# Gate and up of a SwiGLU layer once for 1024 tokens, as 2x2 quarters with seven products

### What does this kernel compute?

```python
# x: (2, 4096, 4096); D_MODEL 4096, D_HIDDEN 11008, RANK 16
def _matmul_lora(x, w, a, b, scale=1.0):
    out = jnp.einsum('bsd,hd->bsh', x, w)
    out = out + jnp.einsum('bsr,hr->bsh', jnp.einsum('bsd,rd->bsr', x, a), b) * scale
    return out
gate = _matmul_lora(x, gate_w, gate_a, gate_b)
up = _matmul_lora(x, up_w, up_a, up_b)
hidden = jax.nn.silu(gate) * up
out = _matmul_lora(hidden, down_w, down_a, down_b)
...
x = x + _layernorm(_L0_attn_ref(_layernorm(x), ...))   # width-3 convolution 4096 -> 3072, block attention, projection
x = x + _layernorm(_L0_ffn_ref(_layernorm(x), ...))
```

### What does the change do?

Both halves of the tokens go through gate and up together. For a unit u (gate or up of 256 hidden features) the weights are four quarters (two halves of the 4096 inputs, two of the 256 features) and the tokens four quarters (two halves of the inputs, the two halves of 512 tokens). TensorE makes seven products of 16 matmuls each in place of eight, in two phases: three in phase one (M5, M2, M1), on sums of token quarters made once, and four in phase two (M6, M3, M4, M7), whose weights are sums and differences. VectorE makes all the weight sums and, from the seven banks, the four quarters of the result; ScalarE evacuates M5 and M2. The weights of two of the quarters are loaded twice per unit. The LoRA terms go in as four 32-row matmuls per unit on four row groups. `hidden` is stored in DRAM (`hid_d`) and loaded again for each half of down, in groups, into memory that gate and up have left. In down the LoRA product is spread over four column groups beside the first chunk, the transposes of a chunk come after two weight buffers of the next one, and the output rows of the first half are finished while down of the second half runs.

The diff, cut to its core:

```diff
+    hid_d = nc.dram_tensor("hid_d", [NT, 128, MCH * 512], BF16).ap()
...
-    def pe_up(pe, t):
-        c0 = t * N_HT
+    def pe_lora_a(pe, t):
         pe.wait_ge(S["gtc"], 16 * (t + 1))
         if t == 0:
+            pe.wait_ge(LS, 16)
             pe.wait_ge(S["ev"], NB * 8)
-            pe.wait_ge(LS, 16)
...
+        for kc in range(DC):
+            i = pe.matmul(B[3][32 * t:32 * t + 32, :], lora[:, kc * 32:(kc + 1) * 32], xln2[t][:, kc, :],
+                          start=(kc == 0), stop=(kc == DC - 1), tile_position=(0, 32 * t))
+        i.then_inc(S["xa"], 1)
+    def pe_phase1(pe, u, i):
+        n = 2 * u + i
+        pe.wait_ge(R1[n % R1_SLOTS], 16 * (n // R1_SLOTS + 1))
+        if i == 0:
+            if u == 0:
+                pe.wait_ge(S["sx"], 8)
+                pe.wait_ge(S["sy"], 2)
+            else:
+                pe.wait_ge(S["r5"], u)
+                pe.wait_ge(S["r2"], u)
+                pe.wait_ge(S["mb"], u)
+        w = raw1[n % R1_SLOTS]
+        for k in range(8):
+            m = pe.matmul(M5[:, :], w[:, k // 4, 1, (k % 4) * 128:(k % 4 + 1) * 128], sx5[:, 8 * i + k, :],
+                          start=(i == 0 and k == 0), stop=(i == 1 and k == 7))
+        if i == 1:
+            m.then_inc(S["m5"], 1)
+        for k in range(8):
+            m = pe.matmul(M2[:, :], w[:, k // 4, 0, (k % 4) * 128:(k % 4 + 1) * 128], sx2[:, 8 * i + k, :],
+                          start=(i == 0 and k == 0), stop=(i == 1 and k == 7))
+        if i == 1:
+            m.then_inc(S["m2"], 1)
+        pe.wait_ge(S["s1"], n + 1)
+        for k in range(8):
+            m = pe.matmul(M1[:, :], us1[n % U1_SLOTS][:, k // 4, (k % 4) * 128:(k % 4 + 1) * 128], sx1[:, 8 * i + k, :],
+                          start=(i == 0 and k == 0), stop=(i == 1 and k == 7))
+        m.then_inc(S["c1"], 1)
+    def pe_phase2(pe, u, i):
+        n = 4 * u + i
+        pe.wait_ge(S["s2"], 3 * (n + 1))
+        if i == 0:
+            if u == 0:
+                pe.wait_ge(S["sy"], 10)
+            else:
+                pe.wait_ge(S["f2"], u)
+        for bank, quad, rhs in ((M6, 3, xln2[1][:, 0:16, :]), (M3, 1, xln2[0][:, 0:16, :]),
+                                (M4, 0, xln2[1][:, 16:32, :]), (M7, 2, xln2[0][:, 16:32, :])):
+            for k in range(4):
+                m = pe.matmul(bank[:, :], u2(n, quad)[:, k * 128:(k + 1) * 128], rhs[:, 4 * i + k, :],
+                              start=(i == 0 and k == 0), stop=False)
+        if i == 3:
+            pe.wait_ge(R2[n % R2_SLOTS], 16 * (n // R2_SLOTS + 1))
+            if u == 0:
+                pe.wait_ge(S["xac"], 1)
+            for j, bank in enumerate((M3, M4, M7, M6)):
+                m = pe.matmul(bank[:, :], raw2[n % R2_SLOTS][32 * j:32 * j + 32, 2048:2176], xa4[32 * j:32 * j + 32, :],
+                              start=False, stop=True, tile_position=(32 * j, 0))
+        m.then_inc(S["c2"], 1)
+    def pe_up(pe):
+        pe_lora_a(pe, 0)
+        pe_g_transposes(pe, NB - 1)
+        pe_lora_a(pe, 1)
+        for u in range(NU):
+            pe_phase1(pe, u, 0)
+            if u == 0:
+                pe.wait_ge(S["xc"], 1)
+                pe.wait_ge(S["gtc"], 32)
+                pe.matmul(PX[:, :], band[0:64, 4 * WP:4 * WP + 128], xy[0:64, :],
+                          start=True, stop=True).then_inc(S["xs"], 1)
+            pe_phase1(pe, u, 1)
+            for i in range(4):
+                pe_phase2(pe, u, i)
     def pe_down(pe, t):
-        c0 = t * N_HT + N_GU
-        pe.wait_ge(S["hid"], (t + 1) * MCH)
-        for kc in range(MCH):
-            i = pe.matmul(B[4][0:RK, :], lora[:, 1024 + kc * RK: 1024 + (kc + 1) * RK],
-                          hidden[:, kc * 512:(kc + 1) * 512], start=(kc == 0), stop=(kc == MCH - 1))
-        i.then_inc(S["xd"], 1)
-        pe.wait_ge(S["xdc"], t + 1)
+        c0 = t * N_DN
         for dc in range(DC):
             n = t * DC + dc
-            if dc >= 2:
+            if n == 0:
+                pe.wait_ge(S["r5"], NU)
+                pe.wait_ge(S["r2"], NU)
+                pe.wait_ge(S["mb"], NU)
+            elif n >= 2:
                 pe.wait_ge(S["dns"], n - 1)
-            done = 0
             for b in range(11):
+                ks = range(8 * b, min(8 * b + 8, MCH))
+                if dc == 0:
+                    for k in ks:
+                        g = group_of(t, k)
+                        if k == ks[0] or k == h_groups[t][g][0]:
+                            pe.wait_ge(HT[g], 16 if t == 0 or g == 11 else 32)
+                        j = k % 4
+                        m = pe.matmul(B[2][32 * j:32 * j + RK, :], lora[:, 1024 + k * RK:1024 + (k + 1) * RK], hch(t, k),
+                                      start=(k < 4), stop=(k >= MCH - 4), tile_position=(0, 32 * j))
+                    if b == 10:
+                        m.then_inc(S["xd"], 1)
                 ch = c0 + dc * 11 + b
+                w = hring[ch % H_SLOTS]
                 pe.wait_ge(HS[ch % H_SLOTS], 16 * (ch // H_SLOTS + 1))
-                for ti in range(8 if b < 10 else 7):
-                    rhs = xabuf[:, :] if done == 0 else hidden[:, (done - 1) * 512: done * 512]
-                    i = pe.matmul(B[dc % 2][:, :], hring[ch % H_SLOTS][:, ti * 128:(ti + 1) * 128], rhs,
-                                  start=(done == 0), stop=(done == 86))
-                    done += 1
+                for ti, k in enumerate(ks):
+                    i = pe.matmul(B[dc % 2][:, :], w[:, ti * 128:(ti + 1) * 128], hch(t, k),
+                                  start=(k == 0), stop=False)
+                if b == 10:
+                    if dc == 0:
+                        pe.wait_ge(S["xdc"], 4 * (t + 1))
+                    i = pe.matmul(B[dc % 2][:, :], w[:, 768:896], xabuf[:, :], start=False, stop=True)
                 i.then_inc(S["hring"], 1)
-            pt3 = BT[6 + dc % 2].rearrange("p (s c) -> p s c", c=128)
-            pe.wait_ge(S["dns"], n + 1)
-            if dc >= 2:
-                pe.wait_ge(S["dntc"], n - 1)
-            for tg in range(4):
-                i = pe.transpose(pt3[:, tg, :], gsil[:, (dc % 2) * 512 + tg * 128:(dc % 2) * 512 + (tg + 1) * 128],
-                                 id_b[:, :])
-            i.then_inc(S["dnt"], 1)
+                if b == 1 and dc > 0:
+                    pe_down_transposes(pe, n - 1)
+        pe_down_transposes(pe, t * DC + DC - 1)
+    def pe_down_transposes(pe, n):
+        dc = n % DC
+        pt3 = BT[6 + dc % 2].rearrange("p (s c) -> p s c", c=128)
+        pe.wait_ge(S["dns"], n + 1)
+        if n < 2:
+            pe.wait_ge(S["hid"], 2 * NU)
+        else:
+            pe.wait_ge(S["dntc"], n - 1)
+        for tg in range(4):
+            i = pe.transpose(pt3[:, tg, :], gsil[:, (dc % 2) * 512 + tg * 128:(dc % 2) * 512 + (tg + 1) * 128],
+                             id_b[:, :])
+        i.then_inc(S["dnt"], 1)
...
+    def v_sx5(ve, i):
+        c = slice(4 * i, 4 * i + 4)
+        ve.tensor_tensor(sx5[:, c, :], xln2[0][:, c, :], xln2[0][:, 16 + 4 * i:20 + 4 * i, :],
+                         op=ALU.add).then_inc(S["sx"], 1)
+    def v_sx12(ve, c0, c1, sem):
+        for i in range(2):
+            ve.tensor_tensor((sx2, sx1)[i][:, :, c0:c1], xln2[1 - i][:, 0:16, c0:c1], xln2[1][:, 16:32, c0:c1],
+                             op=ALU.add).then_inc(S[sem], 1)
+    def v_act_sums(ve):
+        v_sx5(ve, 2)
+        v_sx5(ve, 3)
+        ve.wait_ge(S["gtc"], 24)
+        v_sx12(ve, 0, 256, "sx")
+        ve.wait_ge(S["gtc"], 28)
+        v_sx12(ve, 256, 384, "sx")
+        ve.wait_ge(S["gtc"], 32)
+        v_sx12(ve, 384, 512, "sy")
+        ve.wait_ge(S["xa"], 2)
+        ve.tensor_copy(xy[0:64, :], B[3][0:64, :]).then_inc(S["xc"], 1)
+        v_sum1(ve, 0)
+        v_sum1(ve, 1)
+        ve.wait_ge(S["sx"], 8)
+        ve.wait_ge(S["sy"], 2)
+        for i in range(4):
+            c = slice(4 * i, 4 * i + 4)
+            ve.tensor_tensor(xln2[1][:, c, :], xln2[1][:, c, :], xln2[0][:, c, :], op=ALU.subtract).then_inc(S["sy"], 1)
+            c = slice(16 + 4 * i, 20 + 4 * i)
+            ve.tensor_tensor(xln2[0][:, c, :], xln2[0][:, c, :], xln2[1][:, c, :], op=ALU.subtract).then_inc(S["sy"], 1)
...
+    def v_sum1(ve, n):
+        w = raw1[n % R1_SLOTS]
+        ve.wait_ge(R1[n % R1_SLOTS], 16 * (n // R1_SLOTS + 1))
+        if n >= U1_SLOTS:
+            ve.wait_ge(S["c1"], n - U1_SLOTS + 1)
+        ve.tensor_tensor(us1[n % U1_SLOTS][:, :, :], w[:, :, 0, :], w[:, :, 1, :], op=ALU.add).then_inc(S["s1"], 1)
+    def v_sum2(ve, n):
+        w = raw2[n % R2_SLOTS]
+        u = us2[n % U2_SLOTS]
+        ve.wait_ge(R2[n % R2_SLOTS], 16 * (n // R2_SLOTS + 1))
+        if n >= U2_SLOTS:
+            ve.wait_ge(S["c2"], n - U2_SLOTS + 1)
+        ve.tensor_tensor(u2(n, 3), w2(n, 3), w2(n, 0), op=ALU.add).then_inc(S["s2"], 1)
+        ve.tensor_tensor(u[:, 0:1024], w[:, 1024:2048], w[:, 0:1024], op=ALU.subtract).then_inc(S["s2"], 1)
```

(268 more changed lines are left out.)

93 lines of the change are left out of this document (36 added, 57 removed).

### Where does the old version spend its time?

The page is one execution under the profiler, slowest core; times in us unless marked ns, Lnnn a source line. Parts: engine busy times, 40 slices in busy tenths (PEclk is TensorE's granted clock), DMA queues, the critical chain, the costliest instruction groups (busy, mean ns, idle before and its releaser), DMA issues.

```text
span 5135.0 us, 58377 instructions; the slowest of 8 cores (5086.0 to 5135.0 us)
## 1 busy us (share of the span) xinstructions
PE 4803.0 (94%) x22596; PEld 2182.1 (42%) x22596; DVE 856.6 (17%) x1614; ACT 472.7 (9%) x921; POOL 4.2 (0%) x11
## 2 busy tenths in 40 slices
PE   3999998878999999999989999999999999999995
PEld 2444443433444444444434444444444444444442
DVE  5444444563000000000000000000000000000002
ACT  5100000463000000000000000000000000000001
POOL 0000000000000000000000000000000000000000
PEclk7999999987999999999999999999999999999997
DMA  4344445144455555555455554566555555455555
GB/s 165 93 115 116 115 114 151 50 151 145 144 152 153 153 153 153 153 153 152 127 158 142 142 141 130 152 185 184 183 168 153 152 152 152 124 141 143 141 142 167
DMA packets 341990, 739.42 MB, mean 144 GB/s; under 512 B 38230, under 2 KB 46422, under 8 KB 333270
## 3 DMA queue, kind: packets, MB, share of 16 engines
q1 hardware_dynamic: 340140, 718.21, 48.8%
q10 hardware_dynamic: 1584, 17.48, 0.9%
HBM read 701.99 MB, written 33.55 MB: 143 GB/s over the span
## 4 chain that ended last, share of the span: by engine, by line
PE 90%; DMA 3%; DVE 3%; ACT 2%; issue 2%; DVEq 0%; ACTq 0%; SPq 0%; POOLq 0%
PE bank L414 47%; PE bank L439 23%; PE bank L231 13%; PE bank L381 2%; DMA hring<-gu_s 1%; PE bank L251 1%; DVE st L492 1%; ACT gsil L866 1%; PE bank L425 1%; PE bank L315 1%; PE bank L398 1%; PE bank L207 1%; PE bank L448 0%; ACT tm L800 0%; DMA xw<-xs 0%
## 5 line engine op out<-in xcount | busy, mean ns | idle before, releaser
L414 PE MATMUL bank<-xln,hring 128*128 128x512 bf16 x11008 | 2453.0, 381 | 5.4 <-DMA hring<-gu_s 5.4
L414 PEld LDWEIGHTS bank<-xln,hring 128*128 128x128 bf16 x11008 | 1081.7, 98 | 1319.8 <-issue 64.9
L439 PE MATMUL bank<-hidden,hring 128*128 128x512 bf16 x5504 | 1200.0, 379 | 8.5 <-DMA hring<-dn_s 8.5
L439 PEld LDWEIGHTS bank<-hidden,hring 128*128 128x128 bf16 x5504 | 538.4, 98 | 652.0 <-issue 11.1
L693 DVE TENSOR_TENSOR hidden<-gsil,bank 128x512 bf16<-128x512 bf16 x172 | 118.3, 688 | 2353.8 <-ACT gsil L852 2353.8
L231 PE MATMUL bank<-vt,raw 128*128 128x512 bf16 x1536 | 363.7, 380 | 2.2 <-ACT vt L734 2.2
L231 PE MATMUL bank<-vt,gsum 128*128 128x512 bf16 x1536 | 363.7, 380 | 0.0
L852 ACT ACTIVATE gsil<-bank 128x512 bf16<-128x512 f32 x172 | 102.7, 597 | 2381.1 <-PE bank L414 2381.1
L705 DVE COPY ffn<-bank 128x512 bf16<-128x512 bf16 x64 | 27.2, 425 | 1239.9 <-PE bank L448 1239.9
L231 PEld LDWEIGHTS bank<-vt,raw 128*128 128x128 bf16 x1536 | 150.4, 98 | 183.7 <-issue 2.9
L231 PEld LDWEIGHTS bank<-vt,gsum 128*128 128x128 bf16 x1536 | 150.5, 98 | 182.2 <-issue 1.6
(11 more groups left out here) (91 smaller groups left out, 1311.6 us busy)
## 6 DMA issues: line engine op xcount, KB each, us to landing
hring<-gu_s SPq DMA_DIRECT2D x1032, 256.0 KB, 2.7
hring<-dn_s SPq DMA_DIRECT2D x640, 256.0 KB, 2.7
hring<-gu_s SPq DMA_DIRECT2D x344, 288.0 KB, 2.8
raw<-conv_s SPq DMA_DIRECT2D x192, 384.0 KB, 3.5
xw<-xs SPq DMA_DIRECT2D x9, 2048.0 KB, 8.9
xh<-xs SPq DMA_DIRECT2D x16, 1024.0 KB, 8.1
x_d<-xh SPq DMA_DIRECT2D x16, 1024.0 KB, 10.0
jx<-x_d SPq DMA_DIRECT2D x8, 2048.0 KB, 10.3
```

The source lines that it names most:

```text
L414: i = pe.matmul(bank[:, :], hring[ch % H_SLOTS][:, ti * 128:(ti + 1) * 128], rhs, start=(done == 0), stop=(done == 32))
L439: i = pe.matmul(B[dc % 2][:, :], hring[ch % H_SLOTS][:, ti * 128:(ti + 1) * 128], rhs, start=(done == 0), stop=(done == 86))
```

### What were the times without the change?

| | before |
|---|---|
| time, median of 3 runs | 5106.27 us (5099.48 to 5662.43) |
| time of the profiled execution | 5136.54 us |
| its span on the slowest core, core 3 (all cores: 5086.0 to 5135.0) | 5135.0 us |
| mean granted TensorE clock, core 3 | 0.970 of 2.4 GHz |
| TensorE busy | 4803.0 us, 94% |
| VectorE busy | 856.6 us, 17% |
| ScalarE busy | 472.7 us, 9% |
| read from HBM; written | 701.99 MB; 33.55 MB |
| chain that ended last: TensorE | 90% |
| of it gate and up (L414); down (L439) | 47%; 23% |

### What was expected?

TensorE was taken to set the time in gate and up, at 215 ns a matmul. The sum was 5106 - 296 - 39 - 14 - 25 - 63 - 10 + 35 + 12 + 3 = 4709, stated as 4715 us, range 4660 to 4790.

### What happened to the run time?

The kernel now needs 8.0% less time.

| | before | after |
|---|---|---|
| time, mean | 5101.4 us (5098.56, 5099.48 and 5106.27) | 4692.6 us (4691.37 and 4693.84) |
| ratio, 95% interval | 1 | 0.9199 (0.9172 to 0.9225) |
| time of the profiled execution | 5136.54 us | 4693.84 us |
| its span, slowest core | 5135.0 us, core 3 | 4692.3 us, core 0 |
| VectorE busy | 856.6 us, 17% | 1857.9 us, 40% |

The account below looks back on a forecast made before the run.

Parts of the forecast that it names:

- The pace of TensorE: Gate and up: 512-column matmuls keep 215 ns each beside VectorE's weight sums; 1376 fewer save 296 us.
- No steady stall: Gate and up units: VectorE's work, about 15 us in 24.1, has operands ready before TensorE needs it.
- the way to a slower kernel: Gate and up: VectorE operations or slot waits cost twice, 30 us a unit; kernel near 5230 us; slower by over 2%: 0.02.
- The LoRA terms: Gate and up: 344 matmuls of 32 rows on four row groups overlap partly, 74 us become about 35, 39 less.
- The entry: Start of gate and up: transposes, last x2 store, activation sums, second short wait and lower clock add 35 us.
- the LoRA-A matmuls: Before gate and up: 64 LoRA-A matmuls saved, 14 us less.
- The second wait, before phase two: Entry to gate and up: a second short wait, counted within the 35 us added there.
- the lower clock: Entry to gate and up: a lower clock after the waits, counted within the 35 us added there.
- later transposes: Down: transposing one chunk late removes the 62.8 us that transposes wait for ScalarE.
- its LoRA product: Down: the LoRA product on four column groups should save some 25 of its 37.4 us.
- waits at stage starts: Stage starts: waits that vanish, about 10 us less.
- its two new edges: Down: 12 us added for activation coming back from DRAM before it, 3 us for the start of its second half.

### Why was the prediction right?

The kernel went from 5101.4 to 4692.6 us mainly because gate and up need 1376 fewer matmuls of 512 columns on TensorE, the engine that sets the end there: with an eighth product put back, and nothing else changed but a wait in the first unit, it took 4994.26 us, 301.7 more. The forecast, 4715 us in a range of 4660 to 4790, was 22 us too high. Its mechanism held. That the sum came so near is in part luck: it started from 5106, 5 us too high, and was rounded up by 6, it charged some 20 us too much where gate and up begin, and it credited down with some 20 us too much.

**The pace of TensorE** was taken as 215 ns per matmul from the convolution, where VectorE was already making weight sums. It held: 48 matmuls of phase one took 10.37 us, 216 ns each, and 64 of phase two 13.91 us, 217 ns, beside a VectorE that was busy 52% of the time. 296 us were forecast for the products; a unit with the eighth was 3.45 us longer, 297 us in 86 units.

**No steady stall** was the step on which the rest stood, and the way to a slower kernel was that VectorE's work, counted as 15 us in a unit of 24.1, would cost twice that. It held: with the phase-two sums made twice VectorE's busy time in 1100 us rose from 570 to 796, and the kernel took 4696.85 us. That run doubled the sums alone, not every operation.

**The LoRA terms** were forecast to give back 39 us with the row groups overlapping "partly". Before, 344 matmuls at 0.2155 us were 74 us; after, 86 sets of four at 0.33 us are 28, a gain of 46. Put on a single row group, a set took 0.96 us and the kernel 59 us more. The Trainium skill, "TensorE: Matmul & The Clock Gate", section "Part 3: Packing small matmuls — row/col tiling", has four 32-row tiles of 512 columns 3.07 times as fast as one after another; the trace agrees nearly, 0.96 / 0.33 = 2.9.

**The entry** into gate and up was mis-sized: 35 us were added for it and 14 taken off for the LoRA-A matmuls (the tokens times the small LoRA matrices) that are saved, 21 net. On core 0 of either trace, the kernel before started its LoRA-A matmuls at 1206.5 us and its first product at 1221.3, and spent another 14.2 us (3124.1 to 3138.3) on it for the second half; after, they began at 1210.35 and the first product at 1238.14. That is 16.8 us later for the first product, less the 14.2: 3 us net. One reason is the price of the sums of token quarters, which the forecast put at "some 15 us". It gives no working for them; at the 0.83 ns an element of the 128x512 form, 423 ns, the 20480 elements behind the last wait would be 17 us. The larger forms are cheaper:

```profile
1226.69 2.36 DVE L773 TENSOR_TENSOR sx<-xln 128x2048 bf16<-128x2048 bf16 x2 [9.87 <-DMA x_d<-xh]
1228.96 2.29 DVE L778 TENSOR_TENSOR sx<-xln 128x4096 bf16<-128x4096 bf16 x1
...
1238.14 1.89 PE L479 MATMUL bank<-sx,rawa 128*128 128x512 bf16 x8 [1.05 <-DVE sx L778]
```

This is the timeline of the changed kernel where gate and up begin; L773 and L778 are the sums, L479 the first product. VectorE's wait for the last store of x2 (the rows that are kept in DRAM for the end) is there, 9.87 us, but all the sums behind it fit in 11.3 us (1226.69 to 1237.99), 0.56 ns an element in the largest, and TensorE waits 1.05 us for the last of them, since it computes LoRA-A meanwhile. The second wait, before phase two, is 1.3 us, and the lower clock that was charged as well did not come: the granted clock was 0.74 from 1220 to 1240 us and 1.00 from 1240 on.

**Down** was mis-sized the other way. It was forecast to gain 63 us from later transposes, 25 from its LoRA product, and some 10 from waits at stage starts, less 15 for its two new edges: 83 us. On core 0 it went from 1338 us (672.6 and 665.4) to 1279 (638.1 and 640.7), 59 us. The transposes gave what was forecast or more: put back behind their chunk they cost 69.5 us, as a chunk is 1.16 us longer, not the 0.98 that the idle time showed. The LoRA product on four column groups takes 0.54 us for eight chunks (3356.20 to 3356.74), against 18.72 for 86 before. Of the waits at stage starts none went in down: that for the copy of the LoRA product rose from 2.1 to 3.4 us. What failed most are the edges: 15 us were allowed, and TensorE waits 30.2 us for weights, where it waited 5.4 on this core before, and 4.2 for activation, and three times it takes about 3.5 us for eight matmuls at half clock that take 1.7 at full clock; together over 30 us. Where down begins, 11.3 MB of activation and the weights share DMA engines that are full: between 3370 and 3390 us TensorE worked 6 of 20 us, and one wait for weights was 11.6 us. In the second half one wait of 7.8 us ended 17 us after two 2.1 MB loads of x2 were issued in the same queue, and eight of 0.6 to 2.3 us ended some 10 us after later loads of x2 and stores of finished rows. That these loads cause them is read from the order in time; no run took them away.

On the two core 0 traces the stages add up: gate and up, from the first product to the first matmul of down, 2457 to 2118 us, 339 less; entry 3 more; down 59 less; the end 2 more; together 393 of the 394 us between the spans of 5086.0 and 4692.3. Core 0 was the fastest core before and is the slowest after. On the six cores whose clock was 1.00 through the start of gate and up before (all but cores 2 and 3, at 0.81 from 1250 to 1300 us), gate and up are 338 to 342 us shorter, the entry between 6 shorter and 3 longer, down 59 to 66 shorter, and the spans 394 to 413; the times fell by 409.

### What carries over to other kernels?

Where one engine runs without a wait for thousands of microseconds, an algorithm with an eighth fewer products is worth an eighth of that engine's time as long as the sums it needs go to an engine with room and every one is ready before it is needed; lay out one unit's events against the pace of the engine that sets the end, and then forecast the matmul count times the pace. Price the edges by the larger forms of an operation, and by all the bytes that share the DMA engines just then, the next weights among them, since they were the terms that missed. A wait of 1 us per chunk for the copy of a result goes away when the next chunk's matmuls are put ahead of it.

### What did the runs show of the hardware?

- A bf16 sum in SBUF on VectorE took 423 ns for 512 columns, 684 for 1024, 1220 for 2048 and 2285 for 4096; in f32 with a PSUM operand 512 columns took 0.68 to 0.69 us. The Trainium skill, "VectorE: DVE Perf Modes", section "The perf-mode tier table", gives 1224 ns for a bf16 sum of 2048 in SBUF and 2293 in f32; the traces agree, 1220, and 2283 for the f32 form of before.
- With all eight cores loading at the start of down, core 0's DMA engines moved 320 to 346 GB/s at shares of 0.98 to 1.00, in three stretches of 10 us; 249 GB/s, at a share of 0.79, was the most in the rows that the forecast went by.
- Four 32-row matmuls of 512 columns on four row groups, into four banks, took 0.33 us between 128-row matmuls, and 0.96 on one row group, 0.10 more than four at the stream's pace.
